# Second block of x loaded and turned ahead of Wx, zero products in the wait, squares later, and h of every unit behind its own tanh

## The edit

On SP the loads are now x block 0, x block 1, one half of Wx (IF, 0), Wh 0; on ACT they are b, Wx (OG, 0), Wx (OG, 1), Wx (IF, 1), Wh 1. PE does 46 products of zeros after the transposes of x block 0, then the transposes of x block 1, then 20 more products of zeros, then clears the Z of the last unit, all ahead of the first product with Wx. ACT copies x block 1 ahead of the gates of sweep 0. Two of the last unit's start values go from ACT to DVE, behind the rounding of Wx. In the 16-bit sweeps, h of a unit with c = 0, which was made behind the scan of the next unit, is now made ahead of that scan, as for the units with c = 1. The squares of x go from sweep 1 to sweep 7 and those of Wh from sweeps 2 and 3 to the end; low_H is made at other turns; at the end PE makes the last part of y ahead of the squares of Wx.

```diff
--- before.py
+++ after.py
@@ -50,6 +50,8 @@
 REST = {1: (1, 0, (G, O)), 2: (1, 0, (I, F)), 3: (0, 1, (G, O)), 4: (0, 1, (I, F)), 7: (1, 1, (G, O)), 8: (1, 1, (I, F))}
 
 ORDER = [G, O, I, F]
+
+WARM = [46, 20]
 BANK_ENDS = (O, F)
 
 LOW_FROM = 4
@@ -263,6 +265,11 @@
                                   skip_group_check=True)
         mm.then_inc(done, 1)
 
+    def pe_keep_warm(at, times):
+        for _ in range(times):
+            nc.tensor.matmul(at[:, 0:P], zeros[:, 0:P // 2].bitcast(BF16), zeros[:, 0:P // 2].bitcast(BF16),
+                             start=True, stop=True, skip_group_check=True)
+
     def pe_transpose_x(pe, b):
         pe.wait_ge(x_in[b], 16)
         for k in range(KD):
@@ -341,12 +348,11 @@
                                   stop=i == len(blocks) - 1, skip_group_check=True)
         mm.then_inc(squared, 1)
 
-    def pe_change_squares(pe):
+    def pe_change_squares(pe, n, sweeps):
 
         pe.wait_ge(main.gate_done[1][0], gates_by(SWEEPS))
-        for n, sweeps in enumerate((range(LOW_TO + 1, SWEEPS - 2), [SWEEPS - 2])):
-            pe_gram(n, n == 0, [sent(m, c, slice(2 + r * P, 2 + (r + 1) * P)) for m in sweeps for c in range(C)
-                                for r in range(ROWS)])
+        pe_gram(n, n == 0, [sent(m, c, slice(2 + r * P, 2 + (r + 1) * P)) for m in sweeps for c in range(C)
+                            for r in range(ROWS)])
 
     def pe_wx_squares(pe):
 
@@ -642,9 +648,9 @@
     with es, nc.Block() as block:
         @block.sync
         def _(sp):
-            load_x(sp, 0)
-            for k in range(KD):
-                load_wx(sp, IF, k)
+            for b in range(BLOCKS):
+                load_x(sp, b)
+            load_wx(sp, IF, 0)
             load_wh(sp, 0)
             with nc.allow_non_contiguous_dma("the start state as a column"):
                 sp.dma_start(h0T[:, :], h0.rearrange("(k p) -> p k", p=P)).then_inc(h0_in, 16)
@@ -718,7 +724,7 @@
             act.dma_start(b_rows[:, :], b_in_dram.rearrange("(r n) -> r n", n=P)).then_inc(b_in, 16)
             for k in range(KD):
                 load_wx(act, OG, k)
-            load_x(act, 1)
+            load_wx(act, IF, 1)
 
             nc.scalar.activation(spare[:, :], nc.const_aps.tensor(0.0, [P, 1], F32), ACT.Sigmoid)
             load_wh(act, 1)
@@ -727,15 +733,14 @@
             act.wait_ge(bT_copied, 1)
             act.wait_ge(zeros_made, 1)
             act_start_z(act, *UNITS[2], [G, O, I, F])
+            act_x_high(act, 1)
+            act_xT(act, 1)
 
             turns = [(m, b, c) for m in range(SWEEPS) for b, c in UNITS]
             for now, following in zip([None] + turns, turns + [None]):
                 if following:
                     m, b, c = following
                     act_gates(act, main, m, b, c, m < CHEAP, m >= BY_TANH)
-                if following == turns[0]:
-                    act_x_high(act, 1)
-                    act_xT(act, 1)
                 if now:
                     m, b, c = now
                     act_tanh_cell(act, main, m, b, c, m < CHEAP, m >= BY_TANH)
@@ -743,18 +748,17 @@
                     act_out_gate(act, *following[1:])
                 if following and following[0] >= BY_TANH:
                     act_forget(act, main, *following)
-                if following == turns[1]:
-                    act_start_z(act, *UNITS[-1], [G, O])
-                if now in turns[4:6]:
-                    act_x_squares(act, turns.index(now) - 4)
-                if now in turns[8:10]:
-                    act_wh_squares(act, turns.index(now) - 8)
-                if now in turns[12:14]:
-                    act_wh_squares(act, 2 + turns.index(now) - 12)
-                if now and turns.index(now) - 2 in range(LOW_FROM * 4, LOW_FROM * 4 + 4):
-                    act_low_H(act, *turns[turns.index(now) - 2][1:])
-            for b in range(BLOCKS):
-                act_y(act, main, b)
+                if now and now[0] == LOW_FIRST[0] and now[2] == 0 or now and now[0] == LOW_FIRST[1] and now[2] == 1:
+                    act_low_H(act, *now[1:])
+                if now in [(CHEAP + 1, 0, 1), (CHEAP + 1, 1, 1)]:
+                    act_x_squares(act, now[1])
+                if following == turns[-1]:
+                    act_wh_squares(act, 0)
+            act_y(act, main, 0)
+            act_wh_squares(act, 1)
+            act_y(act, main, 1)
+            for n in range(2, 4):
+                act_wh_squares(act, n)
 
             act.wait_ge(main.flag_made, 1)
             with act.While(lambda: flag(act)):
@@ -781,15 +785,13 @@
             for half in (OG, IF):
                 for k in range(KD):
                     dve_wx_high(dve, half, k)
+            dve_start_z(dve, *UNITS[-1], [G, O])
 
             turns = [(m, b, c) for m in range(SWEEPS) for b, c in UNITS]
             dve_product(dve, main, *turns[0], True, False)
             for last, now, following in zip([None] + turns, turns, turns[1:] + [None]):
                 m, b, c = now
                 dve_scan(dve, main, m, b, c, m < CHEAP, m >= BY_TANH)
-
-                if m < CHEAP and c > 0:
-                    dve_H(dve, main, *last, True, False)
                 if last and last[0] < SWEEPS - 1:
                     dve_delta(dve, *last)
                 if following:
@@ -814,8 +816,7 @@
                     dve_low_change(dve, *last[1:])
                 if last and last[0] == SWEEPS - 1:
                     dve_yT(dve, main, SWEEPS, *last[1:])
-                if m >= CHEAP or c > 0:
-                    dve_H(dve, main, m, b, c, m < CHEAP, m >= BY_TANH)
+                dve_H(dve, main, m, b, c, m < CHEAP, m >= BY_TANH)
             dve_yT(dve, main, SWEEPS, *turns[-1][1:])
             for c in range(C):
                 dve_error(dve, c)
@@ -868,12 +869,14 @@
             nc.tensor.transpose(BT_BANK[:, 0:GATES * C], b_rows[:, :], ident[0:GATES * C, 0:GATES * C]).then_inc(bT_made, 1)
             pe_transpose_x(pe, 0)
             pe.wait_ge(bT_copied, 1)
+            pe.wait_ge(zeros_made, 1)
+            pe_keep_warm(XT_BANK[1], WARM[0])
+            pe_transpose_x(pe, 1)
+            pe.wait_ge(xT_copied, 1)
+            pe_keep_warm(XT_BANK[0], WARM[1])
+            pe.wait_ge(xT_copied, BLOCKS)
+            pe_clear_z(pe, *UNITS[-1], z_cleared)
             for b, c in UNITS:
-                if (b, c) == UNITS[1]:
-                    pe_transpose_x(pe, 1)
-                if (b, c) == UNITS[2]:
-                    pe.wait_ge(xT_copied, BLOCKS)
-                    pe_clear_z(pe, *UNITS[-1], z_cleared)
                 pe.wait_ge(x_high_made, b + 1)
                 pe.wait_ge(z_started[b][c], GATES)
                 for g in ORDER:
@@ -893,10 +896,11 @@
             pe_y(pe, main, SWEEPS, 0, 0)
             pe_sum_sent(pe, 1)
             pe_y(pe, main, SWEEPS, 0, 1)
-            pe_change_squares(pe)
+            pe_change_squares(pe, 0, range(LOW_TO + 1, SWEEPS - 2))
             pe_y(pe, main, SWEEPS, 1, 0)
+            pe_change_squares(pe, 1, [SWEEPS - 2])
+            pe_y(pe, main, SWEEPS, 1, 1)
             pe_wx_squares(pe)
-            pe_y(pe, main, SWEEPS, 1, 1)
             pe_flag(pe, main)
 
             pe.wait_ge(main.flag_made, 1)
```

## The program it belongs to

```python
def lstm_forward(x, h0, Wx, Wh, b):
    Hd = h0.shape[1]
    xW = jnp.einsum('ntd,dg->ntg', x, Wx) + b
    c0 = jnp.zeros_like(h0)

    def step(carry, xw_t):
        prev_h, prev_c = carry
        a = xw_t + prev_h @ Wh
        i = jax.nn.sigmoid(a[:, :Hd])
        f = jax.nn.sigmoid(a[:, Hd:2 * Hd])
        o = jax.nn.sigmoid(a[:, 2 * Hd:3 * Hd])
        g = jnp.tanh(a[:, 3 * Hd:])
        next_c = f * prev_c + i * g
        next_h = o * jnp.tanh(next_c)
        return ((next_h, next_c), next_h)
    (_, _), hs = jax.lax.scan(step, (h0, c0), jnp.swapaxes(xW, 0, 1))
    return jnp.swapaxes(hs, 0, 1)

y = x + lstm_forward(x, cond_1024, Wx, Wh, b)
```

## Baseline

| what | us |
|---|---|
| time, median of 3 (116.94 to 117.27) | 116.97 |
| time of the profiled execution | 116.21 |
| its span on the slowest core | 114.4 |
| DVE busy | 99.7 (87%) |
| ACT busy | 88.4 (77%) |
| PE busy, matmuls | 83.3 (73%) |
| PE busy, weight loads | 61.1 (53%) |
| POOL busy | 4.4 (4%) |
| load of x block 1, issued at 2.2, to its landing | 9.8 |
| copies of x block 1 on ACT (x_high; xT) | 0.60; 0.59 |
| start values of the last unit, two on ACT | 0.92 |
| first scan of sweep 0; of sweep 1, start | 14.66; 24.75 |
| tanh of the cell in 16-bit sweeps, mean of 24 | 0.43 |
| flag made: start, duration | 112.68, 0.14 |
| chain that ended last: DVE / ACT / issue / DMA / PE | 51% / 23% / 11% / 8% / 4% |

### Profiler output for the unedited kernel

The page is one execution under the profiler, slowest core; times in us unless marked ns, Lnnn a source line. Parts: engine busy times, 40 slices in busy tenths (PEclk is TensorE's granted clock), DMA queues, the critical chain, the costliest instruction groups (busy, mean ns, idle before and its releaser), DMA issues.

```text
span 114.4 us, 1993 instructions; the slowest of 8 cores (112.3 to 114.4 us)
## 1 busy us (share of the span) xinstructions
PE 83.3 (73%) x658; PEld 61.1 (53%) x658; DVE 99.7 (87%) x246; ACT 88.4 (77%) x224; POOL 4.4 (4%) x29
## 2 busy tenths in 40 slices
PE   5700894648896864999988888896679886769940
PEld 1300753425673653777766666775457764445830
DVE  0562349999999999999999999999999999998992
ACT  0670399569999896999997888886688999999520
POOL 7000340000000000000000000000000000000000
PEclk9999999999999999999999999999999999999999
DMA  1799200000000000000000000000000000000031
GB/s 64 160 292 320 83 0 0 0 0 9 3 0 0 0 0 0 6 0 0 0 0 6 0 3 0 0 0 0 3 6 0 0 0 0 0 6 0 0 127 59
DMA packets 2266, 3.27 MB, mean 29 GB/s; under 512 B 456, under 2 KB 1488, under 8 KB 2256
## 3 DMA queue, kind: packets, MB, share of 16 engines
q1 hardware_dynamic: 1536, 1.84, 6.1%
q10 hardware_dynamic: 720, 1.32, 3.1%
HBM read 2.63 MB, written 0.52 MB: 28 GB/s over the span
## 4 chain that ended last, share of the span: by engine, by line
DVE 51%; ACT 23%; issue 11%; DMA 8%; PE 4%; ACTq 1%; DVEq 0%
DVE cell L475 16%; DMA wx<-Wx 8%; DVE product L463 8%; ACT gates L393 6%; DVE H_int L487 5%; DVE H L491 4%; ACT gates L390 4%; ACT tanh_cell L414 3%; ACT forget L409 3%; DVE delta L516 3%; ACT gates L396 3%; PE Z L883 2%; PE Z L278 1%; DVE delta L503 1%; ACT tanh L414 1%
## 5 line engine op out<-in xcount | busy, mean ns | idle before, releaser
L278 PE MATMUL Z<-delta,wh_round 128*128 128x256 f16 x352 | 46.2, 274 | 15.4 <-DVE delta L503 4.9
L278 PEld LDWEIGHTS Z<-delta,wh_round 128*128 128x128 f16 x352 | 31.8, 98 | 27.8 <-DVE delta L503 8.6
L390 ACT ACTIVATE gates<-Z 128x256 f32<-128x256 f32 (+1 forms) x52 | 20.2, 389 | 8.7 <-PE Z L883 5.1
L463 DVE TENSOR_TENSOR product<-gates 128x256 f16<-128x256 f16 (+1 forms) x40 | 13.6, 339 | 3.8 <-ACT gates L396 3.5
L396 ACT ACTIVATE gates<-Z 128x512 f16<-128x512 f32 x24 | 14.8, 616 | 0.5 <-PE Z L883 0.5
L475 DVE TENSOR_TENSOR_SCAN cell<-gates,cell,product 128x256 f32<-128x256 f16 (+1 forms) x20 | 14.9, 746 | 0.1
L414 ACT ACTIVATE tanh_cell<-cell 128x256 f32<-128x256 f32 x28 | 11.7, 419 | 3.7 <-DVE cell L475 3.2
L475 DVE TENSOR_TENSOR_SCAN cell<-gates,product 128x256 f32<-128x256 f16 (+1 forms) x20 | 13.7, 684 | 0.1
L414 ACT ACTIVATE tanh<-cell 128x256 f16<-128x256 f32 x24 | 10.3, 429 | 3.7 <-DVE cell L475 3.4
L399 ACT ACTIVATE gates<-Z 128x768 f32<-128x768 f32 x16 | 13.0, 811 | 0.0
L883 PE MATMUL Z<-x_high,wx_high 128*128 128x256 f16 x32 | 5.4, 326 | 7.5 <-DVE wx_high L522 6.7
(11 more groups left out here) (90 smaller groups left out, 120.0 us busy)
## 6 DMA issues: line engine op xcount, KB each, us to landing
wx<-Wx SPq DMA_DIRECT2D x2, 256.0 KB, 7.5
wx<-Wx ACTq DMA_DIRECT2D x2, 256.0 KB, 8.5
wh<-Wh SPq DMA_DIRECT2D x1, 512.0 KB, 9.2
wh<-Wh ACTq DMA_DIRECT2D x1, 512.0 KB, 10.5
x_rows<-x SPq DMA_DIRECT2D x1, 256.0 KB, 3.0
x_rows<-x ACTq DMA_DIRECT2D x1, 256.0 KB, 9.8
out<-y_rows SPq DMA_DIRECT2D x1, 256.0 KB, 2.8
out<-y_rows SPq DMA_DIRECT2D x2, 128.0 KB, 1.8
```

The source lines that it names most:

```text
L278: mm = nc.tensor.matmul(z_of(b, target, g), gate_w(w, k, g, target), moved, start=False, stop=True, skip_group_check=True)
L390: nc.scalar.activation(gate_of(tiles, b, c, G), z_of(b, c, G), ACT.Tanh, scale=DOWN).then_inc(s.gate_done[b][c], 1)
L463: nc.vector.tensor_tensor(out=made, in0=gate_of(tiles, b, c, I), in1=gate_of(tiles, b, c, G), op=ALU.mult).then_inc(s.product_made[b][c], 1)
```

## On the chip

The kernel now needs 1.9% more time.

The changed kernel takes 119.45 us in the median of 10 runs (117.87 to 120.79), the kernel before, with more runs, 116.75 (116.11 to 117.27). The ratio is 1.0186, with a 95% interval of 1.014 to 1.0233: it is slower. The profiled execution took 119.63 us. The granted clock falls from 1.00 to 0.50 (from 2.4 to 1.2 GHz) for 3.4 us on some cores in the kernels before and after; where this falls into sweep 4 it costs that core about 1.1 us (7.22 and 7.27 instead of 6.16 on two cores of the changed kernel).

The account below looks back on a forecast made before the run. It took the start to be bound by the wait for Wx and the 16-bit sweeps by DVE and the tanh, h, scan ring. 116.97 - 1.9 - 0.3 + 0.4 = 115.2, predicted 115.0 us, range 113.7 to 116.2.

Parts of the forecast that it names:

- the end stays, since its path is h, error, worst values and flag: End of the kernel: y partly earlier, but the DVE path from 108.1 to 112.8 us stays, so no gain.
- a gain of 1.9 us at the start: Before sweep 1: work moved into the wait for Wx brings sweep 1's first scan near 22.9 instead of 24.75.
- The second pair of gates gains little: Start: half of Wx stands third in ACT's queue, where x's block landed 9.8 us after issue; little gain there.
- Plus 0.4 for two squares in sweep 7: Sweep 7: two moved squares (0.6 each) land where ACT waits only 0.2 to 0.35 at a time; plus 0.4.
- 0.3 us less from h behind its own tanh: 16-bit sweeps: the drain between product and scan is hidden by h right behind its tanh; worth 0.3 over the sweeps.
- the ring of tanh, h and scan: 16-bit sweeps: tanh, h and scan form one ring, about 1.50 us a unit, against DVE's 1.53 busy.
- The rival named in the forecast: Start: slow zero products end x's work after Wx lands, and ring takes 1.6 a unit: near 117.8; slower 0.06.

## Review

### Why the prediction was wrong

The forecast was 115.0 us, and 119.45 was measured, outside its range and on the other side.

**The main cause of the slower time is 2.5 us more behind all the work, in which PE waits for a block of its own instructions.** Between the flag and the end of the span the kernel took 1.54 us before and 4.00 after, in the mean of the cores. PE reads the flag there and leaves over the body of a loop that is not run; this branch takes 2.5 to 2.9 us on the eight cores, where it took 0.35, SyncE waits 2.5 to 2.9 us for PE where it waited 0.2, and meanwhile a 16 KB block is fetched on PE's queue. Without the zero products the tail is 1.5 us on all cores; the ratio stays at 1.0179, since sweep 1 then starts 1.4 us later. With 34 more products of next to no work in PE's program the tail is 1.6 on all cores, and the ratio falls from 1.0186 to 1.0065. With all 66 zero products kept and only PE's last work in its old order it is 1.6 as well, ratio 1.0129. The kernel before gets the tail on six cores of eight, ratio 1.0231, from 66 short products and the new order alone, while the 66 short products without the new order leave it at 1.0029. In all of these the traces part the cores by one thing: each of the 26 with the long tail fetched a 16 KB block between the flag and the end, and none of the other 62 did; where PE's program was as long as in the changed kernel or longer, 38 cores had fetched one block more by then, 2.4 to 7.2 us before the flag. By the Trainium skill, "Runtime: NRT & Kernel Launch", section "Instruction fetch mechanics", instructions come in blocks of 16 KiB, prefetched in order, and a taken branch to a place outside the blocks held has to wait for a fetch. The traces agree on the block's size and on the wait within the branch. Why the new order of PE's last matmuls, with the program at the same place, mostly leaves that block unfetched until the flag, and on some cores not, is open.

**The forecast's step "the end stays, since its path is h, error, worst values and flag" failed.** The path up to the flag did stay: from sweep 12 to the flag it is 11.65 us before and 11.64 after. But the forecast stopped at the flag, as the chain of waits does. 66 matmuls are 132 instructions (each has a weight load), and nothing in the forecast priced them as code.

**The step "a gain of 1.9 us at the start" failed too, and it was read from one core.** On that core Wx landed at 11.2 us. The page shows the slowest core of the kernel before; on five of the other seven it could round the last three pieces from 9.3 to 9.7 us, on one from 8.3 and on one from 9.8. In the mean, sweep 1 starts 0.46 us earlier, not 1.9 (on core 3, the forecast's own, 24.75 became 23.43). Even there the first scan of sweep 0, forecast at 14.0 instead of 14.66, came at 14.80. Sweep 0 itself did shrink, from 10.1 to 10.9 us before to 8.6 to 9.0 after, but the first scan came 1.25 us later in the mean, at 14.24. PE was quick when Wx came: eight products take about 0.93 us instead of 1.87. That part of the mechanism held, and it comes from the columns streamed, since the same number of products over 2 columns brought nothing. The clock agrees. The profile's clock column reads 1.00 in the kernel before even in the stretch of the slow products, from 11.8 us, but the trace has no clock record of that core before 15.2 us, where one at 1.00 (2.4 GHz) begins; eight products took 1.87 us from 11.8 and 1.05 from 16.3. These records begin at 13.1 to 15.2 us on the eight cores of the kernel before and at 6.8 to 10.0 in the changed kernel, but at 15.8 to 19.0 in the changed kernel without the zero products and at 15.6 to 17.8 with as many over 2 columns. By the Trainium skill, "TensorE: Matmul & The Clock Gate", section "Part 1: The HAM clock gate", the array's default is half its clock and activity releases it. The pace of the rows and the start of the records agree.

**"The second pair of gates gains little" understated the queue.** The half of Wx that went third into ScalarE's queue landed late enough to end the last rounding at 12.44 us instead of 10.66, in the mean. The new order of loads alone, in the kernel before, started sweep 1 1.9 us later and made the kernel slower, ratio 1.0063 (1.0028 to 1.0098). The forecast went by the one core whose last rounding ended at 12.33 us, the latest of the eight.

**"Plus 0.4 for two squares in sweep 7" was mis-sized: sweeps 6 to 8 lost 1.6 us.** Sweep 6 grew from 6.63 to 7.22 and sweep 7 from 6.63 to 7.51. The forecast missed low_H, two more operations of 0.42 us that moved into sweep 6, and judged by ScalarE's idle time, where what counts is that its late gates also hold PE back, and PE's late products the next gates: ScalarE's wait for PE there grew from at most 0.35 to 1.00 us, and DVE's for the gates from next to nothing to 0.70. With this work back at its turns these sweeps were at 6.63, 6.63 and 7.59 again.

**"0.3 us less from h behind its own tanh" did not come.** Sweeps 1 to 5 of core 5 sum to 35.48 us before and 35.50 after. With the squares left beside them they take 0.4 us more. So the new order of h gained nothing: the ring of tanh, h and scan comes out as long as the turn it replaced, 6.16 us for sweep 4 where it was 6.12.

The sum as it should have been, in means of the cores of the two profiled executions: -0.46 at the start, +1.8 in the sweeps (1.6 of it in sweeps 6 to 8, the rest where the clock dipped), +2.5 in the tail, 3.8 us of span. The medians differ by less, 2.7. The profiled execution of the kernel before was quicker than its median (116.21 us), and the long tail does not fall on every core each time: in the other 11 executions of the changed kernel 18 of 88 cores had a span of 115.0 us or less, while the earliest start, the shortest sweeps and the shortest long tail seen add up to 115.8. How much of the gap each of these makes is not shown.

The rival named in the forecast, zero products at PE's slow pace that hold back x's transposes, was half right: the 46 took 3.7 to 5.1 us and the transposes came at 8.4 to 9.8. On three of eight cores they ended the wait for Wx, on the other five its late half did.

### What to carry to other kernels

Filler instructions are not free just because an engine is waiting: they move everything behind them in its program, and a branch near the end pays if the block in which it lands has not been fetched. Look at what lies between the last work and the end of the span, which the chain of waits doesn't show, and try the same kernel with some idle instructions more before judging a change by 2%. Before a gain is read off the wait for a load, look at that wait on every core; and before work is moved to an engine with idle time, ask whether the busy engine waits for its next result.

### What the runs showed of the hardware that was not expected

A few instructions that do next to nothing moved the end of the kernel by 2.4 us: 34 more pairs of them made the changed kernel faster, with a ratio to before of 1.0065 instead of 1.0186. With place and order the same, cores of one execution differed: in the run over 2 columns five had the long tail and three the short one, on the same program. What parts them is whether one 16 KB block of PE's instructions came before the flag: the branch took 0.46 us on those three cores and 2.4 to 3.0 on the five. And with the products of zeros over 128 columns the trace's record of the full clock begins at 6.8 to 10.0 us, without them at 15.8 to 19.0, and with as many over 2 columns at 15.6 to 17.8.
